# Feed-forward with x and h quantised together, in place, in a ring of five, with ScalarE making the rounding steps

**Profile.** How to read it: one execution, slowest core, us unless ns; L and a number is a source line. 1 busy time by engine, 2 the same in 40 slices (tenths; PEclk the granted TensorE clock), 3 DMA queues, 4 the chain that set the end, 5 groups by cost and what they waited for, 6 DMA issues and landing times.

```text
span 3315.6 us, 64203 instructions
## 1 busy us (share of the span) xinstructions
PE 3048.0 (92%) x22756; PEld 1572.7 (47%) x22756; DVE 2704.6 (82%) x5007; ACT 2374.7 (72%) x4380; POOL 1560.4 (47%) x2175
## 2 busy tenths in 40 slices
PE   2996888988869999999999999999999999999997
PEld 1664555655524444444444444444444444444443
DVE  7557999999957888888888888888888888888883
ACT  1441222222208999999999999999999999999997
POOL 3435777777733444444444444444444444444443
PEclk7998999999969999999999999999999999999999
DMA  4771000000040111111111111111111111111110
GB/s 137 224 238 45 0 0 0 0 0 0 0 129 25 39 27 27 40 27 27 38 35 31 36 39 30 31 44 30 30 42 33 31 40 35 31 36 39 30 32 30
DMA packets 127622, 141.48 MB, mean 43 GB/s; under 512 B 22528, under 2 KB 106624, under 8 KB 127360
## 3 DMA queue, kind: packets, MB, share of 16 engines
q1 hardware_dynamic: 127360, 138.03, 15.0%
HBM read 86.84 MB, written 50.33 MB: 41 GB/s over the span
## 4 chain that ended last, share of the span: by engine, by line
PE 54%; ACT 15%; SPq 1%; issue 1%; DMA 0%; DVE 0%; POOL 0%; POOLq 0%; ACTq 0%
PE ps_s L1122 13%; PE ps_e L1142 13%; PE ps_o L1176 12%; PE ps_e L1149 8%; ACT probs L1235 7%; ACT ps_e L1240 5%; ACT held L1246 4%; PE ps_s L1157 3%; PE ps_o L1182 2%; PE ps_o L1179 2%; SPq L903 0%; SPq L932 0%; DVE negmax L1036 0%; DMA v<-v_rows 0%; DMA qT<-nrows 0%
## 5 line engine op out<-in xcount | busy, mean ns | idle before, releaser
L1036 DVE TENSOR_REDUCE negmax<-ps_s 128x1 f32<-128x512 f32 (+3 forms) x2560 | 1426.8, 599 | 263.4 <-PE ps_s L1122 254.1
L987 POOL TENSOR_TENSOR masked<-probs,causal 128x256 f32<-128x256 f32 x1024 | 741.3, 726 | 1272.3 <-ACT probs L1235 730.6
L1235 ACT ACTIVATE probs<-ps_e 128x768 f32<-128x768 f32 (+1 forms) x1536 | 1159.1, 773 | 34.3 <-PE ps_e L1142 16.4
L1122 PE MATMUL ps_s<-kT,qT 96*128 96x512 bf16 (+3 forms) x2560 | 836.9, 355 | 22.9 <-DMA v<-v_rows 16.1
L1240 ACT ACTIVATE ps_e<-ps_e 128x640 f32<-128x640 f32 (+7 forms) x1024 | 700.1, 684 | 132.0 <-PE ps_e L1149 124.9
L1142 PE MATMUL ps_e<-qT,kT 99*128 99x512 bf16 (+3 forms) x3392 | 735.2, 306 | 47.2 <-ACT probs L1235 42.6
L1176 PE MATMUL ps_o<-probs,v 128*32 128x384 f32 (+3 forms) x6912 | 600.8, 411 | 0.0
L1046 DVE TENSOR_SCALAR held<-ps_s 128x512 f32<-128x512 f32 (+3 forms) x768 | 463.6, 617 | 135.2 <-ACT held L1246 79.4
L1149 PE MATMUL ps_e<-kT,qT 99*128 99x512 bf16 (+3 forms) x1728 | 445.6, 324 | 12.8 <-ACT ps_e L1240 2.7
L1142 PEld LDWEIGHTS ps_e<-qT,kT 99*128 99x128 bf16 x3392 | 256.2, 98 | 374.1 <-ACT probs L1235 227.8
L1122 PEld LDWEIGHTS ps_s<-kT,qT 96*128 96x128 bf16 x2560 | 242.2, 97 | 366.2 <-DVE negmax L1036 176.1
(11 more groups left out here) (132 smaller groups left out, 3179.8 us busy)
## 6 DMA issues: line engine op xcount, KB each, us to landing
qk_parts<-parts SPq DMA_DIRECT2D x96, 256.0 KB, 3.7
qT<-qk_parts SPq DMA_DIRECT2D x384, 64.0 KB, 2.7
kT<-qk_parts SPq DMA_DIRECT2D x384, 64.0 KB, 2.8
v_rows<-vout SPq DMA_DIRECT2D x16, 1024.0 KB, 5.1
v<-v_rows SPq DMA_DIRECT2D x64, 256.0 KB, 3.1
xg<-in_L_attn_content_dram SPq DMA_DIRECT2D x4, 2048.0 KB, 17.7
x_again<-in_L_attn_content_dram SPq DMA_DIRECT2D x4, 2048.0 KB, 16.2
out_dram<-xg SPq DMA_DIRECT2D x64, 128.0 KB, 2.9
```

The lines of the kernel that those rows point to most:

```text
L987: pool.tensor_tensor(masked[:, p % MBUF, r], probs_of(m, p)[:, at, :].unsqueeze(1).to_broadcast([P, 2, P]), causal[:], ALU.mult).then_inc( ...
L1036: dve.tensor_reduce(negmax[:, n, key // TPB, q:q + 1], bank_of("scan", k, 0)[:, 0:tiles * P], AX.X, ALU.max, negate=True).then_inc(max_rea ...
L1122: pe.matmul(bank[:, 0:tiles * P], qT[n][0:PR, q * P:(q + 1) * P], kT[n][0:PR, key * P:(key + tiles) * P], start=True, stop=True).then_inc( ...
L1235: act.activation(probs_of(n, p)[:, first:last, :].rearrange("p t q -> p (t q)"), bank[:, 0:(last - first) * P], ACT.Exp).then_inc(exp_read ...
```

**Starting point.**

| what | value |
| --- | --- |
| profiled execution | 3317.28 us |
| its span, granted clock | 3315.6 us, 0.972 |
| PE, DVE, ACT, POOL busy | 92%, 82%, 72%, 47% of the span |
| feed-forward stage | first VectorE instruction at 263.01 us, last down product ends at 946.71 us |
| 420 to 900 us of it (480 us) | PE 418.3, DVE 458.1, ACT 110.0, POOL 357.8 us busy, clock 0.96 |
| 940 to 1006 us | PE 39.8, DVE 36.0 us busy, clock 0.53 |
| first gate product | 4.66 us, the later ones 2.53 |
| load of x again | 4 transfers of 2048 KB, median 16.2 us |

**Computes.**

```python
def fp4_quant_dequant(x):            # along the last dim, blocks of 16
    xb = x.reshape(shape[:-1] + (shape[-1] // BLOCK, BLOCK))
    scale = jnp.max(jnp.abs(xb), axis=-1, keepdims=True) / 6.0
    scale = jnp.maximum(scale, jnp.float32(1e-12))
    xn = xb / scale
    idx = jnp.searchsorted(_MID, jnp.abs(xn))      # grid 0 .5 1 1.5 2 3 4 6
    return (_GRID[idx] * jnp.sign(xn) * scale).reshape(shape)

def fp4_linear(x, w):
    return jnp.einsum('bsk,nk->bsn', fp4_quant_dequant(x), fp4_quant_dequant(w))

def ffn(x):
    h = silu(fp4_linear(x, w_gate)) * fp4_linear(x, w_up)
    return fp4_linear(h, w_down)

xn = layernorm(x)
s = attention(xn)      # softmax over all keys, causal mask put on after it, no renormalising
g = silu(ffn(xn))
out = x + s * g
```

**Change tried.** x of tile n and h of tile n-4 form one item of 960 columns, which stays in place in one of five buffers through all steps. VectorE takes the maxima and scales of the whole item at once. ScalarE normalises x, and makes the steps as |v| times a constant; VectorE takes the larger of that and the smallest step inside its add and subtract passes. GpSimd only scales down and up. TensorE transposes the item and one ScalarE copy takes it out of PSUM. g goes to a buffer of its own, `gate`, which the earlier stages use as scratch; `xg` keeps x, and the second load of x is gone. The loops are unrolled in the program.

```diff
-        xn = sb("f_xn", [P, 2, D], F32)
-        xv = sb("f_xv", [P, 2, D], F32)
-        xmagic = sb("f_xmagic", [P, 2, D], F32)
-        xsc = sb("f_xsc", [P, 2, 3, NX], F32)
-        xq = sb("f_xq", [P, 2, D], F32)
-        xqT = sb("f_xqT", [P, 2, D], F32)
+        AHEAD, RING = 4, 5
+        ITEMS = T + AHEAD
+        WIDE = D + FF
+        NX, NW = D // QB, WIDE // QB
+        STEPS = 2.0 ** 22 - 2.0
+        raw = sb("f_raw", [P, RING, WIDE], F32)
+        magic = sb("f_magic", [P, 2, WIDE], F32)
+        most = sb("f_most", [P, RING, NW], F32)
+        scale = sb("f_scale", [P, RING, NW], F32)
+        inverse = sb("f_inverse", [P, RING, NW], F32)
         gate_out = sb("f_gate_out", [P, 2, FF], F32)
-        h = sb("f_h", [P, 2, FF], F32)
-        hmagic = sb("f_hmagic", [P, 2, FF], F32)
-        hsc = sb("f_hsc", [P, 2, 3, NH], F32)
-        hq = sb("f_hq", [P, 2, FF], F32)
-        hqT = sb("f_hqT", [P, 2, FFC, P], F32)
-        g_out = sb("f_g_out", [P, 2, D], F32)
+        qT = sb("f_qT", [P, 2, DC + FFC, P], F32)
...
-            def steps_of_x(i, p):
-                dve.wait_ge(x_scaled, i + 1)
-                dve.tensor_scalar(xmagic[:, p].bitcast(I32), xv[:, p].bitcast(I32), EXPONENT, None, ALU.bitwise_and).then_inc(x_magic, 1)
-                dve.wait_ge(x_magic, 2 * i + 1)
-                dve.tensor_scalar(xmagic[:, p], xmagic[:, p], 1.0, HALF_STEP, ALU.max, ALU.mult).then_inc(x_magic, 1)
...
+        def has_x(n):
+            return 0 <= n < T
+        def has_h(n):
+            return AHEAD <= n < ITEMS
+        def exists(n):
+            return 0 <= n < ITEMS
+        def cols(n):
+            return slice(0 if has_x(n) else D, WIDE if has_h(n) else D)
+        def blocks(n):
+            return slice(0 if has_x(n) else NX, NW if has_h(n) else NX)
+        def item(n):
+            return raw[:, n % RING, cols(n)]
+            def hidden(n):
+                tile = n - AHEAD
+                dve.wait_ge(gate_silu, tile + 1)
+                dve.wait_ge(products, 2 * tile + 2)
+                wait(dve, turned, n - RING + 1)
+                dve.tensor_tensor(raw[:, n % RING, D:WIDE].rearrange("p (a n) -> p a n", a=2), ps_up[:, :, 0:HALF],
+                                  gate_out[:, tile % 2].rearrange("p (a n) -> p a n", a=2), ALU.mult).then_inc(h_ready, 1)
+            def maxima(n):
+                wait(dve, xn_ready, min(n + 1, T))
+                wait(dve, h_ready, n + 1 - AHEAD)
+                dve.tensor_reduce(most[:, n % RING, blocks(n)], split_blocks(item(n)), AX.X, ALU.max,
+                                  apply_absolute_value=True).then_inc(most_ready, 1)
+            def scales(n):
+                dve.wait_ge(most_ready, n + 1)
+                dve.tensor_scalar(scale[:, n % RING, blocks(n)], most[:, n % RING, blocks(n)], 1.0 / (6.0 * TIES_DOWN),
+                                  SCALE_FLOOR / TIES_DOWN, ALU.mult, ALU.max).then_inc(scale_ready, 1)
+            def inverses(n):
+                dve.wait_ge(scale_ready, n + 1)
+                dve.reciprocal(inverse[:, n % RING, blocks(n)], scale[:, n % RING, blocks(n)]).then_inc(inverse_ready, 1)
+            def add(n):
+                dve.wait_ge(magic_ready, n + 1)
+                dve.scalar_tensor_tensor(out=item(n), in0=magic[:, n % 2, cols(n)], scalar=1.5 * STEPS, in1=item(n),
+                                         op0=ALU.max, op1=ALU.add).then_inc(sum_ready, 1)
+            def subtract(n):
+                dve.wait_ge(sum_ready, n + 1)
+                dve.scalar_tensor_tensor(out=item(n), in0=magic[:, n % 2, cols(n)], scalar=1.5 * STEPS, in1=item(n),
+                                         op0=ALU.max, op1=ALU.subtract).then_inc(rounded, 1)
+            dve.memset(ps_t[FFR:P, (DC + FFC - 1) * P:], 0.0).then_inc(pad_zeroed, 1)
+            for n in range(ITEMS + 1):
+                if has_h(n):
+                    hidden(n)
+                if exists(n):
+                    maxima(n)
+                    scales(n)
+                if exists(n - 1):
+                    add(n - 1)
+                if exists(n):
+                    inverses(n)
+                if exists(n - 1):
+                    subtract(n - 1)
         @block.gpsimd
         def _(pool):
+            def scale_down(n):
+                pool.wait_ge(inverse_ready, n + 1)
+                pool.tensor_tensor(split_blocks(item(n)), split_blocks(item(n)),
+                                   per_block(inverse[:, n % RING, blocks(n)]), ALU.mult).then_inc(v_ready, 1)
+            def scale_up(n):
+                pool.wait_ge(rounded, n + 1)
+                pool.tensor_tensor(split_blocks(item(n)), split_blocks(item(n)),
+                                   per_block(scale[:, n % RING, blocks(n)]), ALU.mult).then_inc(q_ready, 1)
+            for n in range(ITEMS + 2):
+                if exists(n - 2):
+                    scale_up(n - 2)
+                if exists(n):
+                    scale_down(n)
         @block.tensor
         def _(pe):
+            def turn(n):
+                pe.wait_ge(q_ready, n + 1)
+                wait(pe, copied, n)
+                chunks = [c for c in range(DC + FFC) if (has_x(n) if c < DC else has_h(n))]
+                for c in chunks:
+                    rows = P if c < DC + FFC - 1 else FFR
+                    last = pe.transpose(ps_t[0:rows, c * P:(c + 1) * P], raw[:, n % RING, c * P:c * P + rows], t["ident"][:])
+                last.then_inc(turned, 1)
+            def multiply(n, w, ps):
+                for a in range(2):
+                    for c in range(DC):
+                        last = pe.matmul(ps[:, a, 0:HALF], qT[:, n % 2, c, :],
+                                         t["w_in"][:, c, (2 * w + a) * HALF:(2 * w + a + 1) * HALF],
+                                         start=(c == 0), stop=(c == DC - 1))
+                last.then_inc(products, 1)
+            def gate(n):
+                pe.wait_ge(copied, n + 1)
+                wait(pe, gate_silu, n)
+                multiply(n, 0, ps_gate)
+            def up(n):
+                wait(pe, h_ready, n)
+                multiply(n, 1, ps_up)
+            def down(n):
+                tile = n - AHEAD
+                pe.wait_ge(copied, n + 1)
+                wait(pe, out_silu, tile - 1)
                 for c in range(FFC):
                     rows = P if c < FFC - 1 else FFR
+                    last = pe.matmul(ps_o[:, tile % 2, 0:D], qT[0:rows, n % 2, DC + c, :], t["w_out"][0:rows, c, :],
                                      start=(c == 0), stop=(c == FFC - 1))
                 last.then_inc(out_done, 1)
+            pe.wait_ge(pad_zeroed, 1)
+            for n in range(ITEMS + 1):
+                if exists(n):
+                    turn(n)
+                if has_x(n - 1):
+                    up(n - 1)
+                if has_x(n):
+                    gate(n)
+                if has_h(n - 1):
+                    down(n - 1)
         @block.scalar
         def _(act):
+            def normalise(n):
+                wait(act, turned, n - RING + 1)
+                act.activation(raw[:, n % RING, 0:D], t["xg"][:, n * D:(n + 1) * D], ACT.Identity, bias=t["shift"][:, n:n + 1],
+                               scale=t["rstd"][:, n:n + 1]).then_inc(xn_ready, 1)
+            def steps(n):
+                act.wait_ge(v_ready, n + 1)
+                wait(act, rounded, n - 1)
+                act.activation(magic[:, n % 2, cols(n)], item(n), ACT.Abs, scale=STEPS).then_inc(magic_ready, 1)
+            def copy(n):
+                act.wait_ge(turned, n + 1)
+                if has_x(n - 2):
+                    act.wait_ge(products, 2 * (n - 2) + 2)
+                if has_h(n - 2):
+                    act.wait_ge(out_done, n - 1 - AHEAD)
+                chunks = slice(0 if has_x(n) else DC, DC + FFC if has_h(n) else DC)
+                act.activation(qT[:, n % 2, chunks, :],
+                               ps_t[:, chunks.start * P:chunks.stop * P].rearrange("p (c n) -> p c n", n=P), ACT.Copy,
+                               scale=-TIES_DOWN).then_inc(copied, 1)
+            def gate(tile):
+                act.wait_ge(products, 2 * tile + 1)
+                wait(act, h_ready, tile - 1)
+                act.activation(gate_out[:, tile % 2].rearrange("p (a n) -> p a n", a=2), ps_gate[:, :, 0:HALF], ACT.Silu).then_inc(gate_silu, 1)
+            def result(tile):
+                act.wait_ge(out_done, tile + 1)
+                act.activation(t["gate"][:, tile * D:(tile + 1) * D], ps_o[:, tile % 2, 0:D], ACT.Silu).then_inc(out_silu, 1)
+            for n in range(-4, ITEMS + 3):
+                if has_h(n - 3):
+                    result(n - 3 - AHEAD)
+                if exists(n):
+                    copy(n)
+                if has_x(n + 4):
+                    normalise(n + 4)
+                if exists(n + 2):
+                    steps(n + 2)
+                if has_x(n):
+                    gate(n)
...
```

(153 more changed lines are left out.)

1 line of the change is left out of this document (removed).

**Effect.** The edit saved 3.9% of the run time.

The changed kernel takes 3186.61 us (median of 4 runs, 3184.95 to 3187.18) against 3315.86 (3313.7 to 3319.7) for the kernel before in the same series: a ratio of 0.9608, 95% interval 0.9592 to 0.9625, some 129 us less. The profiled execution spans 3184.5 us against 3315.6.

A forecast was written before the change was run, and what follows sets the result against it. TensorE was to bound the feed-forward stage: 64 x 8.5 = 544 us plus 6, 4 and about 20 of drain, 574 instead of 684; 3314 - 110 - 6 (wait for operands) = 3198 us, range 3172 to 3230.

The forecast's parts named there:

- VectorE set the pace before: Feed-forward stage before the change: VectorE's operations sum to about 10.3 us, almost without a gap, setting a tile's 10.45 us.
- TensorE sets the period now: Feed-forward stage after the change: TensorE's work of about 8.5 us per tile sets the period, all other engines under it.
- Its rival: Feed-forward stage: ScalarE table loads and three-operand passes slowed beside GpSimd's give period 10.8 us, about 3330 us; slower: chance 0.04.
- 1.2 each was counted: VectorE in the feed-forward stage: two passes of 960 columns per item, about 1.2 us each.
- 5.5 was forecast: VectorE's work per item in the feed-forward stage after the change: some 5.5 us.
- a way of 16 us: Feed-forward stage: chain from a tile's up product to its h transposes about 16 us; four items of lead leave 22.
- about 1.8 was counted: GpSimd in the feed-forward stage: two passes per item, about 1.8 us each.
- 20 us of drain: End of the feed-forward stage: about 20 us of drain added to 64 x 8.5 us, within 574 us instead of 684.
- booked 6 us: Attention stage: without the second load of x, TensorE's 6.2 us wait for the second head's operands goes, saving 6 us.
- The dip of the clock: Change of stage after feed-forward: the dip, 0.53 granted from 940 to 1006 us, stays; nothing booked for it.

**Why the time fell, and where the prediction held.**

**The main cause: TensorE no longer waits 1.7 to 1.8 us for a rounded h in each tile of the feed-forward stage, because VectorE, whose time per tile set the pace, went from 10.35 to 4.99 us, and h is transposed four tiles behind its x (a lead of four items), which covers the way through h.** The stage's period (the time from one tile to the next) went from 10.4 to 8.55 us, TensorE's own work, and its last product ends 125.7 us earlier (821.02 instead of 946.71); the rest of the kernel gives 5.4 us. VectorE's sum fell in two ways: it lost its waits for GpSimd, an estimated 3.6 us per tile, and the x normalisation, the rounding steps and the write of g left it for ScalarE, while x and h share the passes that stayed.

**That VectorE set the pace before is shown, and its time was to a good part waiting for GpSimd.** The prediction said that VectorE's operations, two of them long for their 16 columns beside GpSimd's, set a period of about 10.45 us (the two starts it names are 10.49 us apart; over 420 to 900 us the mean is 10.4). Timeline of the kernel before, VectorE and GpSimd:

```profile
699.81 1.72 POOL L573 TENSOR_TENSOR f_h<-f_h,f_hmagic 128x704 f32<-128x704 f32 x1
...
700.59 0.98 DVE L500 TENSOR_SCALAR f_xsc<-f_xsc 128x16 f32<-128x16 f32 x1
701.60 0.25 DVE L502 RECIPROCAL f_xsc<-f_xsc 128x16 f32<-128x16 f32 x1
701.61 1.67 POOL L575 TENSOR_TENSOR f_h<-f_h,f_hmagic 128x704 f32<-128x704 f32 x1
701.89 1.42 DVE L504 TENSOR_SCALAR f_xsc<-f_xsc 128x16 f32<-128x16 f32 x1
```

The two operations of 16 columns end at 701.57 and 703.31, GpSimd's passes at 701.53 and 703.28: they end with it, whatever their own length. The reciprocal between them takes 0.25 us and does not wait. At the end of the stage, where GpSimd is idle from 930.54 to 934.12 us, the same kernel shows operations of the blocked kind at their own length:

```profile
931.12 0.18 DVE L522 TENSOR_SCALAR f_hsc<-f_hsc 128x44 f32<-128x44 f32 x1
...
933.51 0.53 DVE L534 TENSOR_SCALAR f_hmagic<-f_hmagic 128x704 f32<-128x704 f32 x1
933.96 0.29 DVE L538 TENSOR_SCALAR xg<-f_g_out 128x256 f32<-128x256 f32 x1
```

In the steady part their means are 0.35, 0.93 and 0.81 us. The normalisation takes 0.41 us at the start of the stage and 0.81 in the steady part, the two 16-column operations 0.17 and then 0.99 and 1.42. An estimate of the waits in VectorE's 10.35 us is the sum of these differences, 0.17 + 0.40 + 0.52 + 0.40 + 0.82 + 1.25 = 3.6 us per tile. That would leave 6.8 us of work of its own, less than TensorE's 8.55. SBUF is the on-chip memory that both engines read and write here. The Trainium skill, "SBUF — State Buffer", section "Who interferes with whom", says that a `tensor_scalar` of VectorE in its two-port mode and a GpSimd instruction take the same pair of ports, one of them blocking fully until the other is done, and that a `tensor_reduce` never contends on trn2; the rows agree: the operations named in this estimate are all of that kind, and the maxima over x keep their 0.42 us beside GpSimd's passes in the three kernels that have them.

VectorE's sum per tile and the period, in four kernels:

| kernel | sum of VectorE's mean durations | period | time |
| --- | --- | --- | --- |
| before | 10.35 us | 10.4 us | 3315.9 us |
| before, two small VectorE operations folded away | 9.58 us | 9.55 us | 3269.0 us |
| before, without GpSimd's add and subtract for h | 8.71 us | 8.9 us | 3219.1 us |
| changed | 4.99 us | 8.55 us (TensorE) | 3186.6 us |

(The second and third were measured in series in which the kernel before took 3317.0 and 3318.6 us.) With the two operations folded away, 1.42 + 0.18 us went and 0.82 us came back at the next one that could be held up; the sum and the period still agree. Without GpSimd's add and subtract, VectorE's instructions are those of before, and the 1424 ns operation takes 175 ns: these two passes had cost 1.64 us of VectorE's time per tile. There TensorE is busy 492 of 500 us as well, so the period alone doesn't name the engine that sets it. The change gains from both sides at once: it takes adds and subtracts off GpSimd and leaves VectorE one small operation of that kind in an item (195 ns). Once, at the start of the stage, the changed kernel has this operation beside a GpSimd pass, and there it takes 1.26 us and ends with the pass, at 290.56 and 290.52 us:

```profile
288.70 1.82 POOL L553 TENSOR_TENSOR f_raw<-f_raw,f_scale 128x960 f32<-128x960 f32 x1
289.30 1.26 DVE L511 TENSOR_SCALAR f_scale<-f_most 128x60 f32<-128x60 f32 x1
```

**That TensorE sets the period now held, to 0.05 us.** The prediction gave its work as 8.5 us; it is 8.55, with TensorE busy 498.6 of 500 us. Its rival, loads of a function table on ScalarE at each change of function and three-operand passes slowed beside GpSimd's, did not come: ScalarE's five operations of an item take 3.7 us, and the whole stage has one load, of 1.28 us, ahead of its first silu, and VectorE's two passes take 1.15 and 1.09 us where 1.2 each was counted. VectorE's sum is 4.99 us where 5.5 was forecast.

**The lead was needed, with about 5 us to spare.** The prediction set a way of 16 us from a tile's up product to its h transposes against 22 us that the lead gives. The changed kernel shows an h product starting at 701.83 us, and the item's scaling up ending one period and 8.4 us later, about 17 us; GpSimd's scaling down, which is on this way, takes 2.61 us where about 1.8 was counted. With a lead of three (one run) the kernel took 3517.1 us, 330 more than with four and 200 more than before the change: TensorE waited 3.34 us for GpSimd in every item, and the period became 13.64 us. So the lead is as much a part of the cause as the relief of VectorE. The move of the steps to ScalarE, in contrast, is worth some 5 us or nothing: with them back on VectorE the kernel took 3191.7 us at the same period of 8.54, and the intervals of the two ratios to before (0.9607 to 0.9637 and 0.9592 to 0.9625) overlap.

**The term that was mis-sized is the drain.** The prediction added 20 us of drain (the time from the last new tile to the end of the stage) to 64 x 8.5 us and had the stage last 574 us and gain 110. It lasts 558 (263.0 to 821.0) and gains 125.7. TensorE's work on 64 tiles already holds the last items' transposes and down products: from the start of the last up product (801.55) to the end there are 19.5 us, in which TensorE waits only 0.34 us. Measured: 5.4 us to the first transposes, 547 for the work on 64 tiles, 2.5 for slow first gate products (5.01 instead of 2.53), and about 3 left for all waits. Counting the drain twice made the stage 16 us too long. The forecast of 3198 us lies only 11 us above the 3186.6 measured because small differences run the other way: it started from 3314.3 where the kernel before measured 3315.9 beside the changed one, it booked 6 us for the rest of the kernel, which gave 5.4, and these medians differ by 129.3 us where the profiled spans differ by 131.1. The range of 3172 to 3230 holds the result.

**The second load of x was worth less than its wait.** The prediction booked 6 us for a wait of 6.2 us. With the load alone put back the wait is there again (6.13 us), but the profiled span grows by 1.7 us and the median by 2.6 (in another series; the ratios to before don't part the two kernels). A lag of 4.48 us behind the wait is down to 1.45 us some 20 us later, because the full clock came back sooner there: products on 512 columns take 0.38 us from 876.3 us on, and without the load one still takes 0.63 at 877.5 us. Of the 5.4 us that the attention stage gained, the load thus explains about 2; the rest isn't explained, and is within the spread of the kernel before (3313.7 to 3319.7 us). The dip of the clock at this change of stage stayed, as predicted: 0.50, the lower of its two levels (1.2 of 2.4 GHz), from 830 to 870 us.

**What to carry to other kernels.**

When an operation on a few columns takes as long as one on hundreds, look at what GpSimd was doing beside VectorE: where both ended together here, the duration was a wait (1424 ns became 175 without GpSimd's passes). Removing such an operation can hand part of the wait to the next one (0.82 of 1.60 us here), while taking work off the other engine removes it. Compare the sum of an engine's durations per tile with the period before asking which engine to relieve, and the way from a tile's product to its next use with the lead in tiles: one tile too little cost more here (330 us) than the whole change gained. Where the engine that sets the period works through to the end, the drain is work of the last tiles that is already in the count.

**What the runs showed that was not expected.**

- A wait of TensorE cost more than itself with the lead of three. With 3.34 us of waiting in each item, the transposes after it took 1.52 us instead of 1.09 and the up products 3.80 instead of 2.53, at a mean granted clock of 0.87; with 1.7 to 1.8 us per tile in the kernel before, most gate products stayed at 2.53 us, at a mean clock of 0.96 from 420 to 900 us.
- Blocking goes the other way too. In the changed kernel GpSimd's scaling down of 960 columns takes 2.61 us and its scaling up, the same operation on the same size, 1.82. The first starts at 705.79 while VectorE's subtract with two SBUF inputs runs until 706.72, 0.93 us later. At the start of the stage, where that subtract has only 256 columns and ends 0.20 us after the scaling down of 960 columns has begun (at 280.46), the scaling down takes 1.87 us. The Trainium skill, "SBUF — State Buffer", section "Who interferes with whom", says that a VectorE instruction with two SBUF inputs contends with a GpSimd one that reads SBUF; the rows agree, with 0.74 us less for 0.73 us less of overlap. It costs nothing here, as GpSimd then waits 4.15 us anyway.
- A wait of 6.1 us for a DMA just behind the change of stage lengthened the span by only 1.7 us. The granted clock was 0.50 around it with and without the load of x that causes it, and came back to full sooner with the load.
